# Carrying the row maxima of an attention kernel: copies out, the step's loads, copies in, and no wait for their landing

## The chip, the cores and the metric

One core of a Trainium2 chip runs the whole program. The metric is the device time of one execution in microseconds (us). TensorE (PE in the profile) multiplies, VectorE (DVE) reduces, ScalarE (ACT) takes exponentials, GpSimd (POOL) does small elementwise work and the gathers, and SyncE (SP) does nothing but wait on semaphores and issue DMAs.

## The reference, cut to what matters

The input is 4 batches of 1,024 tokens of 128 floats. Three blocks follow one another; each adds to the tokens. Blocks 1 and 3 are the same feed-forward block, with 16-head attention inside it and a mixture of 8 experts behind; block 2 is attention with a bias by relative position.

```python
x = x + 0.5 * _L0_ffn_ref(_layernorm(x), ...)     # attention, then top-1 of 8 experts
x = x + _L0_attn_ref(_layernorm(x), ...)          # attention with a relative position bias
x = x + 0.5 * _L0_ffn_ref(_layernorm(x), ...)

scores = jnp.einsum('bhqd,bhkd->bhqk', q, k) * scale      # heads of 8 dimensions
scores = scores + compute_bias(N, N, rel_bias_table)      # block 2 alone
attn = jax.nn.softmax(scores, axis=-1)                    # subtracts each row's maximum
out = jnp.einsum('bhqk,bhkd->bhqd', attn, v)
```

What matters here is the softmax: each query's row of scores needs the maximum over all keys before its exponentials are taken.

## The kernel before, in words

**Units and steps.** Attention is cut into units of four heads of one batch: 3 blocks x 4 batches x 4 quads = 48 units (`UNITS`). A unit has 16 steps (`UNIT_STEPS`), 8 tiles of keys for each half of 512 queries, so there are 768 steps (`STEPS`) and 96 halves. Every engine's program is one loop over the steps, written out by hand; each engine runs its own list in order and meets the others at semaphores.

**Two passes over the scores.** Queries and keys are split into three half-precision parts, 24 rows a head. TensorE first computes the scores with queries on the partitions (`pe_max`, L1044), and VectorE takes maxima along the row (`dve_max`, L1422; L1427 where the bias is added). This pass runs ahead of the second by 13 steps (`LAG` = 3). Then TensorE computes the scores again with keys on the partitions (`pe_score`, L1076), with 27 rows instead of 24: the three more rows of `q_staged` hold the negated maximum of each query in three parts, and so the maximum is subtracted by the matmul itself. ScalarE takes the exponentials (L1309), TensorE multiplies them with the values (L1113).

**The carry of the maxima.** The maxima of a half are ready in `max_turned` (VectorE, L1465) at step 4 of a unit for its own second half, and at step 12 for the next unit's first half; they are wanted at step 8 and at step 16. GpSimd splits them into three parts (`pool_parts`, L823 to L833, semaphore `max_parts`). SyncE carries them, in `carry_max`: it waits for `max_parts`, issues four DMAs to the DRAM tensor `neg_max` (L590, semaphore `max_out`), waits for their landing, issues three DMAs from there into the three rows of `q_staged` (L594, semaphore `max_rows`), and waits for their landing too. TensorE has its own wait for `max_rows` before the first score matmul of a half, in `pe_score`.

**SyncE's other work.** SyncE's list is one queue of 2,330 entries. In step order: at steps 4 and 12 the carry; then `pace`, which holds SyncE until TensorE has computed the first score tile of this step; then the loads of the unit after next, of the near bias and of the strips, where the step number is in one of these lists:

```python
UNIT_LOADS, NEAR_LOADS, STRIP_LOADS = (3, 5, 6, 7, 8, 9, 10, 14), (0, 1, 2, 3, 6, 7, 8, 9), (10, 11, 14, 15)
```

then `sp_between`: in some steps the stores of new queries and keys to DRAM (`store_parts`, L644, semaphore `p_stored`), of head outputs (L655) and their loads (L666, L667), the weights of the experts (`load_w1` L703, `load_w2` L713, each behind a register load of the expert's number, L693), their tokens (L688) and the store of what the experts give (`store_tokens`, L719). Units 16 and 24 are "late units": the eight loads of each (`load_unit`, L564 to L572) are issued together at step 14 of unit 14 and of unit 22, two steps behind the `store_parts` that writes their last input, and `load_unit` waits for the landing of that store (`p_stored`, L564). ScalarE's copy of an expert output (`m_out`, L1406) waits until the store before it has landed (`m_stored`).

Of the kernel before, what the change touches and what calls it, by code (L numbers as in the profile page):

```python
# [20 lines left out]
KT = N // P  # L21
# [6 lines left out]
MAX_ROWS = 3  # L28
# [38 lines left out]
LAG = 3  # L67
# [9 lines left out]
UNITS = BLOCKS * QUADS  # L77
# [221 lines left out]
def stages(nc, k, x, out):  # L299
# [9 lines left out]
    max_parts, max_out, max_rows = k.sem("max_parts"), k.sem("max_out"), k.sem("max_rows")  # L309
# [115 lines left out]
    def stage_of(u):  # L425
        return u // (B * QUADS)

    def is_mid(u):
        return stage_of(u) == 1
# [61 lines left out]
    def load_first(sp):  # L491


        tokens = x.rearrange("b (t p) c -> p (b t) c", p=P)
        for dst, src in (
            (k.x[:, 0:4, :], tokens[:, 0:4, :]), (k.ident[:, :], c["ident"]), (aff1[:, :], w["ffn"]["ln1"]),
            (w_qkv[False][:, :, :], w["ffn"]["qkv"]), (k.x[:, 4:8, :], tokens[:, 4:8, :]),
        ):
            sp.dma_start(dst, src).then_inc(first_in, 16)

    def load_tables(sp):


        for dst, src in ((w_qkv[True][:, :, :], w["mid"]["qkv"]), (table, c["table"]), (near_onehot, c["near_onehot"]), (onehot, c["onehot"]),
                         (table_row[:, :], c["table"].rearrange("b h -> (b h)").unsqueeze(0))):
            sp.dma_start(dst, src).then_inc(tables_in, 16)
# [14 lines left out]
    def load_others(sp):  # L521


        tokens = x.rearrange("b (t p) c -> p (b t) c", p=P)
        sp.dma_start(k.x[:, KT:, :], tokens[:, KT:, :]).then_inc(x_in, 16)
# [54 lines left out]
    def load_strips(sp, u, j):  # L580

        sp.dma_start(strips[u % 2][:, j, :], k.strips[u % QUADS * 4 + j]).then_inc(strips_in[u % 2], 16)

    def carry_max(sp, u, half):

        sp.wait_ge(max_parts, u * 2 + half + 1)
        first = 0 if is_mid(u) else 1
        by_block = k.max_dram.rearrange("s v j (t g c) -> g (j t) s v c", t=4, g=4)
        for g in range(4):
            sp.dma_start(by_block[g][:, :, first:, :], row_parts[g * 32:g * 32 + 16, :, first:, :]).then_inc(max_out, 16)  # L590
        sp.wait_ge(max_out, (u * 2 + half + 1) * 64)

        for s in range(MAX_ROWS):
            sp.dma_start(k.qst[u % STAGED][MAX_AT + s::HEAD_ROWS, first:, half * HALF:(half + 1) * HALF],  # L594
                         k.max_dram[s, first:, :, :].rearrange("v j n -> j v n")).then_inc(max_rows, 16)
        sp.wait_ge(max_rows, (u * 2 + half + 1) * MAX_ROWS * 16)

    def shear_near(sp, quad, piece):

# [1144 lines left out]
    with nc.Block() as block:  # L1744
        @block.sync
        def _(sp):
            load_first(sp)
            load_tables(sp)
            load_weights(sp)
            for key in FIRST:  # L1750
                store_parts(sp, *key)
            for u in range(2):
                for piece in range(len(UNIT_LOADS)):
                    load_unit(sp, u, piece)
            store_bias(sp)
            load_others(sp)
            store_zeros(sp)
            carry_max(sp, 0, 0)
            for step in range(LAST_STEP):
                u, t = divmod(step, UNIT_STEPS)  # L1760
                if u < UNITS:
                    if t == 0 and u < UNITS - 1:
                        if u:
                            sp.wait_ge(scored, seat["exp", u - 1, EXP_TILES - 1] + 1)
                    if t == LAG + 1:
                        carry_max(sp, u, 1)
                        if u + 2 < UNITS and is_mid(u + 2) and not is_mid(u):
                            sp.wait_ge(strips_cut, QUADS * STRIP_CUTS * 16)
                            sp.wait_ge(near_kept, QUADS * 8 * 16)
                    if t == LAG + KT + 1 and u + 1 < UNITS:  # L1770
                        carry_max(sp, u + 1, 0)
                    pace(sp, step)
                    for late in LATE_UNITS:
                        if step == project_step(1, batch_of(late), 1) + STORE_SINCE + 2:
                            for piece in range(len(UNIT_LOADS)):
                                load_unit(sp, late, piece)
                    if u + 2 < UNITS and u + 2 not in LATE_UNITS and t in UNIT_LOADS:
                        load_unit(sp, u + 2, UNIT_LOADS.index(t))
                    if u + 1 < UNITS and is_mid(u + 1) and t in NEAR_LOADS:
                        load_near(sp, u + 1, NEAR_LOADS.index(t))  # L1780
                    if u + 2 < UNITS and is_mid(u + 2) and t in STRIP_LOADS:
                        load_strips(sp, u + 2, STRIP_LOADS.index(t))
                sp_between(sp, step)
            sp.wait_ge(weights_in, 11 * 16)
            sp.wait_ge(finished, (B + 1) * 16)
# [169 lines left out]
```

## Time and profile before

| what | us |
| --- | --- |
| median of three runs | 2430.72 (2418.65 to 2435.77) |
| the profiled execution, its own time | 2413.76 |
| its span, first to last instruction | 2411.9 |
| TensorE busy in it | 2125.8 |
| VectorE busy in it | 1933.1 |
| ScalarE busy in it | 1894.6 |

The profile is of one execution, whose time lies 17 us below the median of the runs. Busy times of different engines overlap. SyncE issues DMAs and is not counted as busy; in the timeline its issues are the rows with SPq, and the time of such a row is how long the issue took, not the transfer.

### The profile page before, as it was taken

The page shows a single profiled execution, that of the slowest core. Times are in us where ns is not written, and L with a number is a line of the kernel's source. Part 1 is how long each engine was busy: PE and PEld are TensorE (multiplying, and loading weights), DVE is VectorE, ACT ScalarE, POOL GpSimd, SP SyncE. Part 2 cuts the span into 40 slices and gives each one's busy share as a digit, 9 for nine tenths or more (in the row PEclk, how much of TensorE's full clock was granted, in tenths as well). Part 3 has the DMA queues.
Part 4 walks back from the last instruction along what each step waited for, and adds up shares of the span by engine and source line. Part 5 has one row for each costly group of instructions (what it writes and reads, how often), then busy time and mean ns, then how long its engine had stood idle before and what let it go on. Part 6 is the DMA issues. An engine that isn't in the chain of part 4 may idle for free. (4 is left out here: it accounts for less than half of the span.)

```text
span 2411.9 us, 59685 instructions
## 1 busy us (share of the span) xinstructions
PE 2125.8 (88%) x22882; PEld 772.6 (32%) x22882; DVE 1933.1 (80%) x3219; ACT 1894.6 (79%) x3553; POOL 769.1 (32%) x1167
## 2 busy tenths in 40 slices
PE   5899888989988999999899999999889888997965
PEld 2222221226422333542233233222222222542255
DVE  6989898995688997568888998999989988578410
ACT  1688798888878877888778888888979878887822
POOL 1352523430443432033333023022071223052362
PEclk7899898899989999999999999999989989998987
DMA  3324422134403435552433333111101103531365
GB/s 101 89 84 136 122 61 72 43 86 132 121 17 87 114 89 156 172 146 67 118 95 100 88 98 93 44 34 44 29 19 42 37 14 103 153 84 43 81 186 137
DMA packets 265567, 213.36 MB, mean 88 GB/s; under 512 B 64241, under 2 KB 219761, under 8 KB 265250
## 3 DMA queue, kind: packets, MB, share of 16 engines
q1 hardware_dynamic: 254018, 201.15, 29.9%
q0 software_dynamic: 11264, 8.40, 2.0%
q8 instruction: 180, 2.95, 0.5%
q14 instruction: 105, 0.86, 0.1%
HBM read 159.62 MB, written 59.77 MB: 91 GB/s over the span
## 5 line engine op out<-in xcount | busy, mean ns | idle before, releaser
L1309 ACT ACTIVATE probs<-psum 128x512 f32<-128x512 f32 x3072 | 1615.5, 602 | 284.8 <-PE psum L1076 176.3
L1422 DVE TENSOR_REDUCE maxes<-psum 128x2 f32<-128x1024 f32 x1216 | 1420.7, 1215 | 231.2 <-PE psum L1044 226.6
L1113 PE MATMUL psum<-probs,v_ones 128*9 128x256 f32 (+1 forms) x11520 | 978.3, 413 | 0.1
L1076 PE MATMUL psum<-q_staged,k_staged 27*128 27x512 f16 x3072 | 799.8, 399 | 46.2 <-DMA q_staged<-neg_max 19.8
L1044 PE MATMUL psum<-k_staged,q_staged 24*128 24x512 f16 x3072 | 624.2, 403 | 158.9 <-DVE maxes L1422 121.7
L1427 DVE CUSTOM_DVE_ANT_0 biased<-psum,strips 128x512 bf16<-128x512 f32 x640 | 407.6, 685 | 80.1 <-PE psum L1044 65.8
L1044 PEld LDWEIGHTS psum<-k_staged,q_staged 24*128 24x128 f16 x3072 | 146.0, 92 | 884.4 <-DVE maxes L1422 519.5
L1076 PEld LDWEIGHTS psum<-q_staged,k_staged 27*128 27x128 f16 x3072 | 225.6, 91 | 174.6 <-ACT probs L1309 84.5
L1113 PEld LDWEIGHTS psum<-probs,v_ones 128*9 128x9 f32 x11520 | 172.4, 89 | 324.2 <-issue 232.9
L825 POOL TENSOR_SCALAR max_rest<-max_turned 128x32 f32<-128x32 f32 x96 | 28.3, 294 | 646.2 <-DVE max_turned L1465 643.9
L969 POOL DMA_INDIRECT x_tokens<-expert_out,rows x64 | 100.8, 1575 | 68.1 <-DMA expert_out<-m_out 50.7
L823 POOL TENSOR_SCALAR max_rest<-max_turned,far_bias_rows 128x32 f32<-128x32 f32 x32 | 12.9, 404 | 343.2 <-DVE max_turned L1465 343.2
L1096 PE MATMUL psum<-near,ident_near 64*64 64x256 f16 (+4 forms) x2560 | 120.5, 256 | 0.0
L1245 PE MATMUL psum<-m_yt,m_w 128*128 128x128 f32 x816 | 105.4, 289 | 10.4 <-ACT m_yt L1387 10.3
L843 POOL TENSOR_TENSOR o_heads_t<-values,weight_recips 128x512 f32<-128x512 f32 x24 | 30.5, 1272 | 251.7 <-DMA weight_recips<-recips 251.6
L1245 PEld LDWEIGHTS psum<-m_yt,m_w 128*128 128x128 f32 x816 | 99.4, 201 | 21.9 <-ACT m_yt L1387 12.8
L1256 PE MATMUL psum<-m_w,m_hidden 128*128 128x128 f32 x816 | 99.5, 279 | 0.0
L1256 PEld LDWEIGHTS psum<-m_w,m_hidden 128*128 128x128 f32 x816 | 94.2, 193 | 11.6 <-ACT m_hidden L1392 9.5
L958 POOL DMA_INDIRECT sorted_tokens<-o_zn,rows x64 | 63.0, 984 | 88.4 <-PE psum L1076 58.1
L1392 ACT ACTIVATE m_hidden<-psum 128x512 f32<-128x512 f32 x102 | 57.3, 596 | 23.6 <-PE psum L1245 22.7
L1096 PEld LDWEIGHTS psum<-near,ident_near 64*64 64x64 f16 x2560 | 46.5, 105 | 73.1 <-issue 73.1
L1406 ACT ACTIVATE m_out<-psum 128x384 f32<-128x384 f32 x34 | 16.7, 490 | 54.2 <-PE psum L1256 34.6
(167 smaller groups left out, 1306.5 us busy)
## 6 DMA issues: line engine op xcount, KB each, us to landing
m_w<-in_w SPq DMA_DIRECT2D x204, 256.0 KB, 3.3
near<-bias_near SPq DMA_DIRECT2D x128, 160.0 KB, 3.0
strips<-bias_strips SPq DMA_DIRECT2D x64, 288.0 KB, 3.1
k_staged<-k_parts SPq DMA_DIRECT2D x192, 48.0 KB
heads<-heads_t SPq DMA_DIRECT2D x384, 18.0 KB
m_y<-sorted_tokens SPq DMA_DIRECT2D x34, 192.0 KB, 3.6
expert_out<-m_out SPq DMA_DIRECT2D x34, 192.0 KB, 3.2
q_staged<-q_parts SPq DMA_DIRECT2D x128, 48.0 KB
```

What stands on the lines that cost most here:

```text
L958: pool.indirect_dma_start(out=k.sorted[p], out_offset=bass.IndirectOffsetOnAxis(ap=rows[p][:, t:t + 1], axis=0), in_=zn[:, t, :], in_offse ...
L969: pool.indirect_dma_start(out=k.x[:, b * KT + t, :], out_offset=None, in_=k.moved[at % 2], in_offset=bass.IndirectOffsetOnAxis(ap=rows[at ...
L1044: last = pe.matmul(slots[at % 2][:, s, :], k.qst[u % STAGED][rows_, 1, qtile * P:(qtile + 1) * P], k.kst[u % STAGED][rows_, chunk * HALF:( ...
L1076: mm_ = pe.matmul(bank[:, :], k.kst[p][rows_, kt * P:(kt + 1) * P], queries, start=True, stop=not biased_)
L1096: mm_ = pe.matmul(bank[keys * P // 2:(keys + 1) * P // 2, lo - half * HALF:hi - half * HALF], ident_near[rows_, rows_], near[u % 2][rows_, ...
L1113: last = pe.matmul(heads_bank[32 * j:32 * j + VC, columns], k.v[:, batch_of(u) * KT + kt, u % QUADS * 4 + j, :], probs[:, step % 3 * 4 + j ...
L1245: last = pe.matmul(bank[:, q * P:(q + 1) * P], w1[done % 2][r][:, q * P:(q + 1) * P], y_t[:, r * P:(r + 1) * P], start=True, stop=True)
L1256: last = pe.matmul(bank[:, r * P:(r + 1) * P], hidden[r][:, q * P:(q + 1) * P], w2[done % 2][r][:, q, :], start=q == 0, stop=q == 3)
L1309: act.activation(probs[:, step % 3 * 4 + e % 4, :], bank[:, :], ACT.Exp, scale=unscale[is_mid(u)]).then_inc(taken, 1)
L1392: act.activation(hidden[r][:, :], bank[:, :], ACT.Gelu_apprx_tanh).then_inc(taken, 1)
L1422: dve.reduce_max(maxes[u % 2][:, half, 2 * i:2 * i + 2, t, chunk], slot, AX.X).then_inc(drained, 1)
L1427: last = dve.tensor_tensor_reduce(out=biased[:, at % 2 * 2 + s, :], in0=slot[:, s, :], in1=strips[u % 2][:, 2 * i + s, first:first + HALF] ...
```

## The change

`carry_max` is cut in two. `carry_out` waits for `max_parts` and issues the four DMAs to DRAM; ahead of that it now waits for `max_rows` of the half before. `carry_in` waits for `max_out` and issues the three DMAs into `q_staged`; the wait for their landing that stood behind them is gone. In steps 4 and 12 `carry_out` stands where `carry_max` stood, and `carry_in` stands behind `pace` and behind the step's loads, ahead of `sp_between`. The carry of the very first half stands as it did, both parts in a row.

```diff
-    def carry_max(sp, u, half):
+    def carry_out(sp, u, half):
+        if u * 2 + half:
+            sp.wait_ge(max_rows, (u * 2 + half) * MAX_ROWS * 16)
         sp.wait_ge(max_parts, u * 2 + half + 1)
         first = 0 if is_mid(u) else 1
         by_block = k.max_dram.rearrange("s v j (t g c) -> g (j t) s v c", t=4, g=4)
         for g in range(4):
             sp.dma_start(by_block[g][:, :, first:, :], row_parts[g * 32:g * 32 + 16, :, first:, :]).then_inc(max_out, 16)
+
+    def carry_in(sp, u, half):
+        first = 0 if is_mid(u) else 1
         sp.wait_ge(max_out, (u * 2 + half + 1) * 64)
         for s in range(MAX_ROWS):
             sp.dma_start(k.qst[u % STAGED][MAX_AT + s::HEAD_ROWS, first:, half * HALF:(half + 1) * HALF],
                          k.max_dram[s, first:, :, :].rearrange("v j n -> j v n")).then_inc(max_rows, 16)
-        sp.wait_ge(max_rows, (u * 2 + half + 1) * MAX_ROWS * 16)
...
-            carry_max(sp, 0, 0)
+            carry_out(sp, 0, 0)
+            carry_in(sp, 0, 0)
...
                     if t == LAG + 1:
-                        carry_max(sp, u, 1)
+                        carry_out(sp, u, 1)
                         if u + 2 < UNITS and is_mid(u + 2) and not is_mid(u):
                             sp.wait_ge(strips_cut, QUADS * STRIP_CUTS * 16)
                             sp.wait_ge(near_kept, QUADS * 8 * 16)
                     if t == LAG + KT + 1 and u + 1 < UNITS:
-                        carry_max(sp, u + 1, 0)
+                        carry_out(sp, u + 1, 0)
                     pace(sp, step)
...
                     if u + 2 < UNITS and is_mid(u + 2) and t in STRIP_LOADS:
                         load_strips(sp, u + 2, STRIP_LOADS.index(t))
+                    if t == LAG + 1:
+                        carry_in(sp, u, 1)
+                    if t == LAG + KT + 1 and u + 1 < UNITS:
+                        carry_in(sp, u + 1, 0)
                 sp_between(sp, step)
```

No other engine's list changes, and in SyncE's list no DMA changes its place: neither 4 nor 12 is in a list of loads. What moves is waits. The rows below are SyncE's, and a wait is written at the first instruction behind it. signal21 is `max_parts`, signal22 `max_out`, signal23 `max_rows`, signal40 is `scored` (the semaphore of `pace`), signal41 tells how many score banks ScalarE has emptied (the store of an expert's output waits for it), signal70 and signal71 are the splitting and the storing of new queries and keys.

Step 4 of unit 43, second half, where an expert's output is stored next; before:

```order
L703 DMA m_w_0_2<-in_w 128x512
L590 DMA neg_max<-max_parts 16x3x32 [waits signal21]
L590 DMA neg_max<-max_parts 16x3x32 x3
L594 DMA q_staged<-neg_max 4x512 [waits signal22]
L594 DMA q_staged<-neg_max 4x512 x2
L719 DMA expert_out<-m_out 128x3x128 [waits signal41,signal40,signal23]
L693 TENSOR_LOAD tile_expert [waits signal41,signal82]
```

The same place now:

```order
L709 DMA m_w_0_2<-in_w 128x512
L593 DMA neg_max<-max_parts 16x3x32 [waits signal21,signal23]
L593 DMA neg_max<-max_parts 16x3x32 x3
L601 DMA q_staged<-neg_max 4x512 [waits signal22,signal40]
L601 DMA q_staged<-neg_max 4x512 x2
L725 DMA expert_out<-m_out 128x3x128 [waits signal41]
L699 TENSOR_LOAD tile_expert [waits signal41,signal82]
```

The store of the expert's output has lost the wait for `max_rows`, which the next half's first copy out has now; the wait of `pace` has moved from the store to the first copy in.

Step 12 of unit 14, where the last input of late unit 16 is stored; before:

```order
L594 DMA q_staged<-neg_max 4x512 [waits signal22]
L594 DMA q_staged<-neg_max 4x512 x2
L644 DMA q_parts<-p_part 128x2x512 [waits signal70,signal40,signal23]
L644 DMA q_parts<-p_part 128x512
L644 DMA k_parts<-p_part 128x2x512
L644 DMA k_parts<-p_part 128x512
L570 DMA q_staged<-q_parts 24x2x1024 [waits signal71,signal40]
```

The same place now:

```order
L601 DMA q_staged<-neg_max 4x512 [waits signal22,signal40]
L601 DMA q_staged<-neg_max 4x512 x2
L650 DMA q_parts<-p_part 128x2x512 [waits signal70]
L650 DMA q_parts<-p_part 128x512
L650 DMA k_parts<-p_part 128x2x512
L650 DMA k_parts<-p_part 128x512
L570 DMA q_staged<-q_parts 24x2x1024 [waits signal71,signal40]
```

The four stores follow the copies in with no wait for their landing between them; the late unit's loads keep their wait for the stores.

## Rows read from the trace of the kernel before

**Rows 1.** The page's first part: busy time, share of the span, instructions.

```profile
PE 2125.8 (88%) x22882; PEld 772.6 (32%) x22882; DVE 1933.1 (80%) x3219; ACT 1894.6 (79%) x3553; POOL 769.1 (32%) x1167
```

**Rows 2.** SyncE's waits: line waited at, what ended it: us in total, times, longest.

```profile
SPq L590 <- POOL max_parts L833: 314.5, 67, 10.0
...
SPq L567 <- DMA q_staged<-neg_max: 79.2, 65, 1.6
```

**Rows 3.** TensorE's waits, same columns.

```profile
PE psum L1044 <- DVE maxes L1422: 121.7, 317, 5.2
...
PE psum L1076 <- DMA q_staged<-neg_max: 19.8, 22, 3.1
...
PE psum L1044 <- DMA k_staged<-k_parts: 6.2, 2, 4.2
...
PE psum L1076 <- ACT m_out L1406: 4.4, 3, 1.8
```

**Rows 4.** Timeline around one carry: start, length, engine, instruction, idle before it.

```profile
1508.63 0.59 PE L1076 MATMUL psum<-q_staged,k_staged 27*128 27x512 f16 x2
...
1508.92 0.20 DVE L1465 STREAM_TRANSPOSE max_turned<-row_max 128x32 f32<-128x32 f32 x1
...
1511.39 1.73 SPq L590 DMA_DIRECT2D neg_max<-max_parts  x4
...
1514.22 1.66 SPq L594 DMA_DIRECT2D q_staged<-neg_max  x3
...
1517.28 0.90 SPq L644 DMA_DIRECT2D q_parts<-p_part  x2
```

**Rows 5.** The chain that ended last, at 1515 and 2058 us: start, length, what.

```profile
1515.37 1.89 DMA q_staged<-neg_max
...
2058.64 1.81 DMA q_staged<-neg_max
...
2060.47 2.06 DMA expert_out<-m_out
```

**Rows 6.** TensorE's timeline, the three rows that waited for the expert output's copy.

```profile
605.95 0.78 PE L1076 MATMUL psum<-q_staged,k_staged 27*128 27x512 f16 x2 [1.83 <-ACT m_out L1406]
...
1018.02 0.78 PE L1076 MATMUL psum<-q_staged,k_staged 27*128 27x512 f16 x2 [1.64 <-ACT m_out L1406]
...
2063.17 0.87 PE L1076 MATMUL psum<-q_staged,k_staged 27*128 27x512 f16 x2 [0.88 <-ACT m_out L1406]
```

**Rows 7.** Timeline around the loads of the two late units, SyncE and TensorE.

```profile
753.59 1.57 SPq L594 DMA_DIRECT2D q_staged<-neg_max  x3
756.39 1.29 SPq L644 DMA_DIRECT2D q_parts<-p_part  x2
...
761.21 0.31 SPq L570 DMA_DIRECT2D q_staged<-q_parts  x1
...
767.43 0.39 PE L1044 MATMUL psum<-k_staged,q_staged 24*128 24x512 f16 x2 [4.24 <-DMA k_staged<-k_parts]
...
1182.45 0.39 PE L1044 MATMUL psum<-k_staged,q_staged 24*128 24x512 f16 x2 [1.92 <-DMA k_staged<-k_parts]
```

**Rows 8.** Timeline of two late carries: SyncE's issues and TensorE's wait.

```profile
404.19 0.43 SPq L667 DMA_DIRECT2D values<-heads  x1
404.66 1.83 SPq L590 DMA_DIRECT2D neg_max<-max_parts  x4
...
410.90 0.61 PE L1076 MATMUL psum<-q_staged,k_staged 27*128 27x512 f16 x2 [3.10 <-DMA q_staged<-neg_max]
...
936.79 1.85 SPq L590 DMA_DIRECT2D neg_max<-max_parts  x4
...
943.89 0.39 PE L1076 MATMUL psum<-q_staged,k_staged 27*128 27x512 f16 x2 [1.41 <-DMA q_staged<-neg_max]
```

**Rows 9.** SyncE's timeline around the carry at 1164 us, which has gathers beside it.

```profile
1164.06 1.73 SPq L590 DMA_DIRECT2D neg_max<-max_parts  x4
1168.87 1.66 SPq L594 DMA_DIRECT2D q_staged<-neg_max  x3
```

## The prediction

> **What bounds the kernel now.** I read the page first. TensorE is busy for 2125.8 us of 2411.9 (88%), VectorE and ScalarE for about 80% each [rows 1]: no engine is free enough that another could be called the bound, and what is to be won is idle time of TensorE. So I read TensorE's waits next [rows 3]. Most of its idle time is VectorE's doing (121.7 us, L1422), and the change does not touch that. Three kinds of wait do lie near the change: 19.8 us in 22 places for the maxima (`q_staged<-neg_max`), 6.2 us in two places for keys of a new unit, 4.4 us in three places for ScalarE's copy of an expert's output. Then I read SyncE's waits [rows 2]: the instruction behind the copies in waits for their landing, 1.2 us each (79.2 us in the 65 places where it is L567; in most others another line stands there). Against this, SyncE stands idle for 314.5 us at L590 alone because GpSimd has no new maxima yet. SyncE has slack in most halves, so most of the time given back to it is only waited out a little further on. I then followed the timeline from each of the 96 carries to the next, to find the places where it is not.
>
> **What the change removes: the wait for the landing.** At one carry the third copy in has been issued at 1514.22 + 1.66 = 1515.88, and SyncE's next issue comes at 1517.28: 1.4 us [rows 4]. Over the carries this gap is 1.2 to 1.5 us; I take 1.3. Two parts of the gain can be excluded at once. The maxima themselves do not come sooner: in rows 4 the way from VectorE's turn (1508.92) over GpSimd, the issue of four copies (1.73 us), their landing (1514.22) and the three copies in (1.66 us) has the same links as before, and TensorE waits for `max_rows` by itself. And no load is issued earlier than the copies in: neither step 4 nor step 12 has one.
>
> What comes 1.3 us sooner is everything behind the copies in until SyncE next waits for another engine. It counts in three kinds of place:
>
> 1. *The store of an expert's output.* At 2058.64 + 1.81 = 2060.45 the landing of the copies in lets SyncE go on, it issues the store (L719), this lands 2.06 us later, and ScalarE's next output copy has waited for it; this stands on the chain that ended last [rows 5]. ScalarE's wait reaches TensorE in three places, for 1.83, 1.64 and 0.88 us [rows 6]. Each has a carry just ahead of the store. The gain is 1.3, 1.3 and, since no more is there, 0.9: 3.5 us. What is late next is TensorE's own work, in which these stretches are dense.
> 2. *The late units.* SyncE issues the stores of new queries and keys (L644) at 756.39, 1.23 us behind the end of the copies in (753.59 + 1.57 = 755.16); the late unit's loads wait for these stores and start at 761.21, and TensorE, which had waited 4.24 us, starts at 767.43 [rows 7]. All links follow each other, so the 1.2 us passes through. The second place, with a wait of 1.92 us at 1182.45, has the same form. Together 2.5 us. VectorE waits for strips right behind, but these are issued behind the same loads and move with them.
> 3. *Carries that start late.* At 404.66 and 936.79 the first copy out follows another DMA issue by 0.04 us (404.19 + 0.43 = 404.62, and the same at the other): SyncE came from a backlog that it had worked off with next to no rest since the carry before, and TensorE then waited 3.10 and 1.41 us for the maxima [rows 8]. Starting the backlog 1.3 us sooner gives 1.3 us at each: 2.6 us. Seven more carries start over 0.1 us after their maxima are there, but TensorE waits behind only one of them, at 237 us, where SyncE has all but caught up with `pace` on the way; I add 0.4 us for it, the bounds being 0 and 1.3.
>
> Gains: 3.5 + 2.5 + 2.6 + 0.4 = 9.0 us.
>
> **What it adds: the wait of `pace` between copies out and copies in.** It asks for the first score tile of the step. This tile's matmuls stand right behind the maxima's matmuls of the step in TensorE's list, and VectorE's turn, from which the carry begins, comes only after these maxima. In rows 4 it is done by 1508.63 + 0.59 = 1509.22 at the latest, and the copies in go out at 1514.22, five microseconds later. The wait is checked while SyncE stands waiting for the landing of the copies out anyway. Cost 0. If that cover were gone, each carry would start its copies in late, and TensorE pays at each of the 22 places.
>
> **What it adds: the wait for the last half's `max_rows` ahead of the copies out.** The landing it asks for is eight steps old. It is checked ahead of the wait for `max_parts`, in which SyncE stands idle. Cost 0; where the carry is late, 0.05 us from the usual gap between issues in rows 8. One carry, at step 4 of unit 14, also gets the two waits for the strips and the near bias in front of its copies in; both were met hundreds of microseconds before.
>
> **What it brings together: other transfers under the landing of the copies in.** The next DMA is issued at once now, and its bytes move while the maxima land. The trace before never shows this order, so I bound it. From below: 0, as the copies in stand ahead in the same queue; a gain is excluded, since nothing that was ahead of them is taken away. From above: the copies out at 1164.06, with four gathers of GpSimd issued beside them, landed 1168.87 - 1164.06 - 1.73 = 3.08 us behind the last issue, where those of rows 4 took 1514.22 - 1511.39 - 1.73 = 1.10 us [rows 9]: 2 us more. Nearer to the case here are copies in with expert weights of 256 KB moving in their own queue, as in rows 5: the last copy lands 1.81 us from its issue, and at the place of rows 4, where none move, it takes 1.89 us [both in rows 5]. No lengthening shows, so I stay near the lower end: 0.05 us in 22 places, 1.1 us.
>
> The Trainium skill ("DMA: Bandwidth & Descriptors", section "Latency and other measured facts") speaks against the change at this point: it gives the access time of HBM as 0.2 us on average and 2 us under high load, and calls it the main part of a DMA's fixed cost. By that rule in full the time would be that of rival B below; the 2 us of rows 9 agree with its upper figure, for traffic from another queue. The same page's section "Queues, rings and completion order" says that a semaphore's increment waits only for earlier writes of its engine, which would leave later loads without effect and the sum at 9.0.
>
> **The sum.** 9.0 - 1.1 = 7.9, so 8 us. The profiled execution took 2413.76 us and would take 2405.8. The median of the runs is 2430.72, 17 us above it; the same 8 us off that is 2422.7, and I predict 2422. That is 0.33%. A measurement of this kernel can tell about 1%, or 24 us, from no change.
>
> **The rivals.**
>
> *A, more relief than I count.* If each of the 19.8, 6.2 and 4.4 us of waits near the change [rows 3] hung on SyncE and vanished, 30.4 us would go: 2430.72 - 30.4 = 2400. For it: SyncE is dense with DMA issues in the expert stretches. Against it: in 19 of the 22 waits for the maxima the copies out had started within 0.1 us of `max_parts`, so these hang on the length of the carry, which stays.
>
> *B, slower: contention under the landing.* The DMA behind the copies in lengthens their landing by the 2 us of rows 9 at the 22 places where TensorE already waits. 22 x 2 = 44 us less the 9 gained: 2430.72 + 35 = 2466. It decides as soon as the landing grows by more than 9.0/22 = 0.4 us. For it: the following DMA can be a 256 KB store of small packets (rows 4, rows 7). Against it: the follower is mostly a single load of 48 KB, and in five expert places it is a register load, which moves nothing for 1 us.
>
> *C, the change does nothing.* No load falls between the copies, so the overlap in its name does not occur; if `pace` or another wait simply takes up the 1.3 us everywhere, also in the three kinds of place, the time stays at 2431. For it: SyncE's idle 314.5 us. Against it: the chain of rows 5 has the removed wait on it.
>
> **How the numbers follow.** My forecast 0.60, C 0.22, A 0.09, B 0.09. Forecast and C both lie within 1%. A reaches the bound of 1% only with almost everything, and I give 0.06 to faster; B's mild forms stay within 1%, and I give 0.06 to slower. Within 1%: 0.88. The range takes the forecast, C and the spread of the medians, for which the three runs give 12 us below and 5 us above: from 2402, where A begins, to 2444, where B's mild forms end.
>
> **What would show it.** Right: SyncE's wait "<- DMA q_staged<-neg_max" gone from the instruction behind the copies in, and its waits for `max_parts` longer by near the same sum (100 us or more); TensorE's waits for ScalarE's `m_out` near 1 us in total instead of 4.4, those for `k_staged` near 3.7 instead of 6.2, the two waits of rows 8 near 1.8 and 0.1. Its other waits for the maxima as before. Wrong: landing of the copies in at TensorE more than 1.9 us behind their last issue (B); the wait of `pace` showing at the copies in for tens of microseconds; or VectorE's and TensorE's busy times changed, which nothing here touches.

## The result, and the profile after

The changed kernel takes 2410.99 us (median of 20 runs), against 2426.65 us for the kernel before in the same comparison (20 runs). The ratio is 0.9963, with a 95% interval of [0.9945, 0.9981]: 9 us less, where 8 were forecast. This ratio is not the quotient of the two medians; by the medians alone it would be 15.7 us (0.9935). I go by the ratios throughout. They leave out slowed executions, of which the experiments below have two (4908.72 us with the wait gone at ten carries, 2442.12 us with the loads on the path). It is a small gain, within the 1% that I had called no change, but the interval excludes 1.

The page after: TensorE, VectorE and ScalarE have the busy times of [rows 1] within 0.5%, so the work is the same and the question is idle time.

```profile
span 2413.2 us, 59759 instructions
...
PE 2134.8 (88%) x22882; PEld 768.8 (32%) x22882; DVE 1929.9 (80%) x3219; ACT 1894.8 (79%) x3553; POOL 769.2 (32%) x1167
```

Its span is 1.3 us longer than that of before, though the ratio says 9 us shorter. The granted TensorE clock of the two profiled executions is 0.937 after and 0.940 before, and over the runs here with a clock of 0.92 or more the time rises by about 1.5 us when this clock is 0.001 lower. So two spans can't be compared for 8 us; waits can.

SyncE's waits after (line, what ended it, us in total, times, longest). Lines behind `carry_in` are six higher than before; the copies out are L593 instead of L590, the copies in L601 instead of L594.

```profile
SPq L589 <- POOL max_parts L839: 456.9, 87, 10.0
SPq L598 <- DMA neg_max<-max_parts: 111.2, 90, 2.8
SPq L572 <- PE psum L1082: 107.3, 69, 4.3
...
SPq L567 <- PE psum L1082: 75.9, 78, 4.0
...
SPq L601 <- PE psum L1082: 14.6, 34, 0.6
```

The wait `<- DMA q_staged<-neg_max` of [rows 2] is gone: no row of the view names it any more. Over all lines it was 114.2 us in 94 places. The 456.9 us at L589 are not to be set against the 314.5 us of [rows 2] alone, because in the view of before the same wait stands at two lines. The other one, and one line of `pace` in the same view:

```profile
SPq L586 <- POOL max_parts L833: 127.7, 19, 9.3
...
SPq L572 <- PE psum L1076: 93.5, 74, 4.3
```

Added up over all lines, SyncE's waits for `max_parts` went from 442.2 to 458.8 us, only 16.6 us more. Its waits that end with a matmul of TensorE, as `pace` does, went from 388.1 to 514.5 us, 126.4 us more. So most of what SyncE got back it now waits out at `pace`.

The 14.6 us that the view puts down to `pace` at the copies in (L601) are hardly a wait. The issue of the first copy in takes 0.54 us (median) both before and after, with `pace` there or not, and the view counts a score tile that ends while this issue runs.

TensorE's waits after, to be read against [rows 3]:

```profile
PE psum L1050 <- DVE maxes L1428: 116.4, 296, 5.4
...
PE psum L1082 <- DMA q_staged<-neg_max: 17.8, 22, 2.9
...
PE psum L1082 <- ACT m_out L1412: 2.1, 2, 1.2
...
PE psum L1050 <- DMA k_staged<-k_parts: 2.0, 1, 2.0
```

The waits near the change went from 19.8, 4.4 and 6.2 us to 17.8, 2.1 and 2.0. The rows of TensorE's timeline between 73 and 2290 us that have idle time ahead of them add up to 187.7 us before (419 rows) and 177.9 after (414 rows): 9.8 us less. I use this sum for the experiments too, as it hangs less on the clock than the time does.

The expert store of [rows 5], in SyncE's timeline after:

```profile
2055.89 1.61 SPq L601 DMA_DIRECT2D q_staged<-neg_max  x3
2057.55 0.44 SPq L725 DMA_DIRECT2D expert_out<-m_out  x1
```

The store follows the third copy in by 2057.55 - 2055.89 - 1.61 = 0.05 us; it was 1.35 us. The late unit of [rows 7] after, SyncE's rows and then TensorE's:

```profile
755.52 1.57 SPq L601 DMA_DIRECT2D q_staged<-neg_max  x3
757.13 1.62 SPq L650 DMA_DIRECT2D q_parts<-p_part  x2
...
762.21 0.31 SPq L570 DMA_DIRECT2D q_staged<-q_parts  x1
...
768.26 0.39 PE L1050 MATMUL psum<-k_staged,q_staged 24*128 24x512 f16 x2 [2.01 <-DMA k_staged<-k_parts]
```

From the first copy in to the unit's first load it was 761.21 - 753.59 = 7.62 us and is 762.21 - 755.52 = 6.69. TensorE waits 2.01 us where it waited 4.24.

### The profile page after: what moved, and what is told of

It is laid out like the page before. It is cut to its first block and busy times, and to the rows that moved or that the text cites. A ratio compares the mean times of both kernels' runs of the same rounds, so it can differ in the third digit from the quotient of the medians.

```text
span 2413.2 us, 59759 instructions
## 1 busy us (share of the span) xinstructions
PE 2134.8 (88%) x22882; PEld 768.8 (32%) x22882; DVE 1929.9 (80%) x3219; ACT 1894.8 (79%) x3553; POOL 769.2 (32%) x1167
## 5 line engine op out<-in xcount | busy, mean ns | idle before, releaser
L1082 PE MATMUL psum<-q_staged,k_staged 27*128 27x512 f16 x3072 | 808.5, 402 | 48.1 <-ACT probs L1315 17.9
L1322 ACT ACTIVATE heads_t<-psum 128x512 f32<-128x512 f32 x96 | 58.2, 606 | 0.1
```

What stands on the lines that cost most here:

```text
L1082: mm_ = pe.matmul(bank[:, :], k.kst[p][rows_, kt * P:(kt + 1) * P], queries, start=True, stop=not biased_)
L1322: act.activation(heads_t[:, :], heads_bank[:, :], ACT.Copy).then_inc(heads_sb, 1)
```

## The experiments

All were timed against the kernel before. Two runs repeat the change and undo its main part, two ask at which carries it counts, the rest price the single parts of the carry. A carry's number is twice its unit plus its half.

**The changed kernel again, as a yardstick beside the next three.**

> The changed kernel once more, as the yardstick of this chip. Theory (SyncE's relief at few places): 0.996 of before, TensorE's waits for m_out near 2 us and for k_staged near 2 us in total. Rival (the gain is a luckier granted clock): ratio anywhere from 0.993 to 1.003, and at equal granted clock the spans of both kernels are the same.

Measured: 2414.83 us, ratio 0.9968 [0.9942, 0.9993]. The gain repeats. The idle sum is 182.9 us. Against the 177.9 of the first profile this shows that one profile's sum is good to some 5 us.

**The wait for the landing put back, all else as changed.**

```diff
         # end of carry_in
+        sp.wait_ge(max_rows, (u * 2 + half + 1) * MAX_ROWS * 16)
```

> The changed kernel with the wait for the landing of the copies in put back right behind them; pace stays between the copies. Theory: all of the gain goes, 0.999 to 1.002 of before, and TensorE's waits for m_out (4.4 us) and k_staged (6.2 us) are those of before. Rival, that the gain comes from the place of pace or from the clock: 0.996 as the changed kernel.

Measured: 2428.76 us, ratio 1.0028 [1.0002, 1.0053]. The gain is gone, and the rows of before are back. SyncE's waits in this kernel (two rows), then TensorE's (three):

```profile
SPq L589 <- POOL max_parts L840: 441.8, 86, 10.5
...
SPq L567 <- DMA q_staged<-neg_max: 80.1, 63, 1.4
```

```profile
PE psum L1083 <- DMA q_staged<-neg_max: 19.3, 24, 2.9
...
PE psum L1083 <- ACT m_out L1413: 5.8, 5, 2.9
PE psum L1051 <- DMA k_staged<-k_parts: 4.5, 2, 3.6
```

The removed wait is therefore the cause of the gain. By this pair it is worth 1.0028 - 0.9968 = 0.006 of the time, 14 us with some 8 us of uncertainty; a kernel below prices the same wait at 10 us. That it is worth more than the whole change brings is thus not shown. What is left here, +0.28%, or 7 us, falls to the rest of the change, or to chance.

**The wait gone only at the ten carries that my prediction needs, and gone only at the other 86.** The ten are those ahead of the expert stores, the late units and the late carries.

```diff
+        if u * 2 + half not in (7, 15, 24, 30, 37, 39, 40, 46, 87, 88):
+            sp.wait_ge(max_rows, (u * 2 + half + 1) * MAX_ROWS * 16)
```

> The wait stays gone behind ten of the 96 carries (numbers 7, 15, 24, 30, 37, 39, 40, 46, 87, 88, counted from 0, two a unit), and is put back behind the other 86. Theory that only the three kinds of place count: 0.996 to 0.997 of before, 7 to 9 us gained, with m_out and k_staged waits as in the changed kernel. Rival, that relief is spread over all carries: about a tenth of the gain, 0.9995.

> The mirror of the run before: the wait is put back behind those ten carries and stays gone behind the other 86. Theory: no gain, 0.999 to 1.001 of before, m_out and k_staged waits as before (4.4 and 6.2 us). Rival, relief spread over all carries: nine tenths of the gain, 0.9965.

Measured: 2421.24 us, 0.9981 [0.9959, 1.0003], with the wait gone at the ten; 2419.12 us, 0.998 [0.9961, 0.9999], with it kept at the ten ("not in" made "in"). The ends are 0.9968 and 1.0028. Neither of my theories fits: each kernel alone has some four fifths of the way from the one end to the other (0.0047 and 0.0048 of 0.006), which together is more than the whole. With intervals of 0.002 to either side the times don't divide the gain between the ten and the other 86.

TensorE's idle time says more. I added it up from the maxima of each carry (the end of `max_parts`) to those of the next, in the three kernels with the wait (before, the one with all waits kept, the one with an extra wait below; idle sums 187.7, 195.6, 185.1, mean 189.5) and in six without (the changed kernel twice, and the four below that change only waits or `pace`; mean 180.7). The difference is 8.8 us. In six stretches every kernel with the wait lies above every one without, and the means differ by 1.6 us behind carry 40, 1.5 behind 22, 1.5 behind 16, 1.4 behind 24, 1.0 behind 8 and 0.9 behind 87. The late units' stretches (behind 30 and 46) give 1.0 us each, with overlap. All of these but carry 22 are places of the prediction. With three kernels against six, chance alone would part about one stretch in 84 in this way, so among 96 one such stretch means little. One stretch is worse in every kernel without the wait, behind carry 88, by 1.3 us: TensorE's wait for `m_out` that this row of the changed kernel shows.

```profile
2099.57 0.78 PE L1082 MATMUL psum<-q_staged,k_staged 27*128 27x512 f16 x2 [1.16 <-ACT m_out L1412]
```

The two kernels of this section test the places one by one. Idle time in us, the two groups first (lowest to highest), then the kernel with the wait gone at the ten, then the one with it kept at the ten:

| stretch behind carry | with the wait | without | gone at the ten | kept at the ten |
| --- | --- | --- | --- | --- |
| 8 | 4.0 to 4.6 | 2.5 to 3.9 | 3.6 | 4.2 |
| 16 | 6.5 to 7.4 | 5.1 to 6.1 | 4.9 | 7.0 |
| 24 | 1.1 to 1.8 | 0 | 0 | 0.4 |
| 87 | 0.8 to 0.9 | 0 | 0 | 0.7 |
| 88 | 0 to 0.9 | 1.2 to 2.4 | 0.4 | 1.8 |
| 40 | 1.6 to 2.9 | 0 to 1.1 | 0.8 | 0.8 |
| 22 | 2.9 to 3.2 | 1.3 to 1.7 | 1.8 | 1.9 |
| 30 | 6.1 to 7.2 | 4.4 to 6.9 | 6.4 | 6.3 |
| 46 | 1.8 to 3.2 | 1.5 to 2.2 | 2.3 | 2.2 |

Behind 8, 16, 24 and 87 the relief goes with the ten, as the prediction had it (at 24 and 87 with a part of it left where the wait is kept). Behind 40 it is there although the wait is kept at 39 and 40, and behind 22, 30 and 46 the two kernels don't differ, so there nothing shows that the ten do it. The loss behind 88 goes with the other 86: it is there where the relief behind 87 is mostly not, and all but absent where that relief is whole. All these are single profiles. The idle sums of the two kernels, 185.0 us (gone at the ten) and 187.9 (kept at the ten), lean to the ten, but by less than two profiles of one kernel differ. What part the other 86 have in the gain stays open.

**The copies in ahead of `pace` and of the step's loads, the landing still waited for only at the next carry.**

```diff
                         carry_out(sp, u, 1)
+                        carry_in(sp, u, 1)
...
                     pace(sp, step)
...
-                    if t == LAG + 1:
-                        carry_in(sp, u, 1)
```

> The changed kernel with the copies in directly behind the copies out again, ahead of the wait of pace and the step's loads; the landing of the copies in is still waited for only ahead of the next copies out. Theory P: the 4 us by which the kernel with the landing wait kept stood over the kernel before come from what stands between the copies (pace, and each carry 0.05 us longer). Then this kernel gains them back: ratio to before 0.9945 to 0.995 against 0.996 to 0.997 of the changed kernel, and the copies in are issued 1.04 us behind the landing again, not 1.09. Theory N (my prediction's cost of 0 for pace): same as the changed kernel, 0.9965.

Measured: 2413.89 us, 0.9968 [0.994, 0.9995]; the gap from the landing of the copies out to the copies in has a median of 1.09 us over 96 carries (before 1.09, changed 1.14). This is theory N: `pace` between the copies costs 0.05 us a carry and nothing that the time shows.

**The wait ahead of the copies out taken to a step in which nothing hangs on it.** As the kernel above, with the `max_rows` wait moved from `carry_out` to behind `pace` of steps 2 and 10.

> As the kernel without pace between, and the wait for the last half's max_rows is taken from ahead of the copies out to behind pace of the step ahead of them (steps 2 and 10). Theory W: a wait that is long met still takes 0.05 us on the carry's path when it stands right ahead of max_parts; then the copies out start 0.03 us behind their releaser instead of 0.08 and the ratio is 0.001 lower than with it (0.9935 to 0.9945). Theory N: no difference beyond the noise of 0.0015.

Measured: 2409.82 us, 0.996 [0.9937, 0.9982]. The copies out start 0.03 us behind GpSimd's maxima (median), as before, where they start 0.07 us behind in the changed kernel. Against the kernel above the time moves by 0.0008, inside the noise. This kernel differs from the one before by a single thing: the wait for the landing stands in a later step instead of behind the copies in. So 0.996 is the price of the removed wait by itself, 10 us (4 to 15 by the interval), with neither `pace` between the copies nor a second wait ahead of them.

**That wait added to the kernel before, alone.**

```diff
     def carry_max(sp, u, half):
         ...
+        if u * 2 + half:
+            sp.wait_ge(max_rows, (u * 2 + half) * MAX_ROWS * 16)
```

> The kernel before with one more wait alone, for the last half's max_rows ahead of the copies out; it is always met, since the kernel before waits for the same landing behind its copies in. Theory W: 0.05 us at each carry on the way to the maxima, at some 22 places where TensorE waits for them: +1 us, ratio 1.0005; a ratio of 1.0015 (4 us) would put all of the unexplained cost on this wait. Theory P: 1.000, and the cost lies in what stands between the copies.

Measured: 2426.1 us, 1.0015 [0.9995, 1.0035], with the copies out 0.05 us later at each carry (median 0.073 against 0.027). The median asks for 4 us, the interval allows nothing, and TensorE's idle sum, 185.1 against 187.7 us, shows no loss. Inconclusive by itself; the kernel without this wait, below, bears on it.

**Ten met waits between the landing and the copies in.**

```diff
         sp.wait_ge(max_out, (u * 2 + half + 1) * 64)
+        for _ in range(10 if u * 2 + half else 0):
+            sp.wait_ge(max_out, (u * 2 + half) * 64)
```

> The changed kernel with ten more waits between the landing of the copies out and the copies in, each long met, to measure the price of the carry's path: by 0.05 us each the carries get 0.5 us longer. If TensorE pays at the 22 places where it already waits for the maxima: +11 us on the changed kernel, ratio 1.001, and its waits for the maxima rise from 17.8 to some 29 us. If more places come up (those where the maxima now land just in time): more than that, 1.003. If the carries had slack: 0.9965 as the changed kernel.

Measured: 2414.41 us, 0.9978 [0.9956, 1.0], and the landing gap stays at its median of 1.14 us. The edit didn't do what it was for. The ten waits became five instructions of two waits each at 95 carries (60234 instructions instead of 59759, 475 more), and the trace shows them ahead of the landing, not behind it. The six wait instructions of the carry at 1901.86 us (count, then shortest, median and longest in ns, then first and last start):

```profile
L600 SPq EVENT_SEMAPHORE  x6: 17/28/706, 1903.6 to 1903.9; - x6
```

Five pass within 0.3 us, and the sixth stands for 0.71 us until the landing. At 93 of 95 carries it is the same, with 0.31 us (median) from the first start to the last. So the ten waits did take time, but under a wait that ended later anyhow, and as a price of the path this run says nothing.

**The `max_rows` wait ahead of the copies out left away.** It isn't needed, because `pace` asks for a later result of the same landing.

```diff
     def carry_out(sp, u, half):
-        if u * 2 + half:
-            sp.wait_ge(max_rows, (u * 2 + half) * MAX_ROWS * 16)
```

> The changed kernel without the wait for the last half's max_rows ahead of the copies out. It isn't needed: pace of the step before asks for a score tile of that half, and TensorE makes it only behind max_rows. Theory W (the wait alone cost 4 us in the kernel before with it added): the copies out start 0.03 us behind their releaser and the ratio goes down by 0.001 to 0.0016 against the changed kernel, to 0.995. Theory N: no more than 1 us, 0.9965, and the 4 us of that run were something else.

Measured: 2411.77 us, 0.9952 [0.9931, 0.9973]. The start is back at 0.03 us. The median is 0.0011 under the changed kernel's, the intervals overlap widely, and the idle sum is 177.8 us against its 177.9 and 182.9. So the 4 us of the extra wait aren't confirmed. TensorE's waits for the maxima are less in this profile, 13.2 us in 18 places, against 17.8 in 22 and 19.0 in 25 in the two profiles of the changed kernel.

**Two loads of every unit truly between the copies.** In the kernel as changed no load of a unit stands in steps 4 and 12, the steps of the carries.

```diff
-UNIT_LOADS, ... = (3, 5, 6, 7, 8, 9, 10, 14), ...
+UNIT_LOADS, ... = (4, 5, 6, 7, 8, 9, 12, 14), ...
```

> The changed kernel with two loads of every unit moved from steps 3 and 10 to steps 4 and 12, where they are issued between the copies out and the copies in, so that the overlap of which the change speaks takes place. Theory O (overlap for nothing): the issue of 0.3 to 0.4 us lies under the 1.1 us for which SyncE waits for the copies out; the copies in still go out 1.1 us behind the last copy out, and the ratio is that of the changed kernel or up to 0.001 lower. Theory B (contention, my rival): the load's bytes lengthen the landing of the copies out or in by 0.4 to 2 us, TensorE's waits for the maxima rise from 17.8 to 26 us or more, ratio 1.000 or above.

Measured: 2410.88 us, 0.9949 [0.9925, 0.9972]. A carry in SyncE's timeline of this kernel:

```profile
1507.40 1.73 SPq L593 DMA_DIRECT2D neg_max<-max_parts  x4
1509.22 0.34 SPq L572 DMA_DIRECT2D q_staged<-q_parts  x1
1510.21 1.66 SPq L601 DMA_DIRECT2D q_staged<-neg_max  x3
```

The load's issue, 0.34 us, lies inside the wait, and the copies in still start 1510.21 - 1507.40 - 1.73 = 1.08 us behind the copies out. TensorE's waits for the maxima in this kernel and SyncE's wait for the landing:

```profile
PE psum L1082 <- DMA q_staged<-neg_max: 18.2, 22, 2.6
```

```profile
SPq L601 <- DMA neg_max<-max_parts: 68.2, 85, 2.6
```

22 places and 18.2 us, against 22 and 17.8; SyncE's idle wait fell from 111.2 to 68.2 us because it works meanwhile. This is theory O. The gap's median over all carries is 1.09 us, as before: the wait of `pace` now stands at the load and not at the copies in. The contention of theory B doesn't show with the load's bytes moving under the copies out.

**The same two loads, behind the wait for the landing.**

```diff
         sp.wait_ge(max_out, (u * 2 + half + 1) * 64)
+        if step is not None:
+            ...                                       # unit v = step // UNIT_STEPS + 2, unless it is late
+                load_unit(sp, v, UNIT_LOADS.index(t))
```

> The same two loads, but issued behind the wait for the copies out and ahead of the copies in: every carry becomes 0.35 to 0.4 us longer, which prices the carry's path. If TensorE pays only at the 22 places where it waits for the maxima already: +8 us on the kernel with the loads between the copies, waits for the maxima 26 us. If halves that now just come in time pay too: 12 us or more. If the carry has slack: no difference between the two.

Measured: 2426.64 us, 0.9995 [0.9969, 1.002]. The same carry, in SyncE's timeline, and TensorE's waits:

```profile
1507.95 1.73 SPq L593 DMA_DIRECT2D neg_max<-max_parts  x4
1510.81 0.31 SPq L572 DMA_DIRECT2D q_staged<-q_parts  x1
1511.16 1.66 SPq L605 DMA_DIRECT2D q_staged<-neg_max  x3
```

```profile
PE psum L1086 <- DMA q_staged<-neg_max: 25.6, 30, 2.9
```

The gap is 1511.16 - 1507.95 - 1.73 = 1.48 us, 0.40 more (the medians are 1.47 and 1.09). TensorE's waits for the maxima rise by 7.4 us, and 8 places come up in addition to the 22; its whole idle sum rises from 175.5 to 184.2 us. The ratios differ by 0.0046, 11 us, with some 8 us of uncertainty. This is the price of the carry's path: 0.4 us on each of 96 carries costs 7 to 11 us, about 20 to 30 us for each us. If this price holds for smaller steps too, the 0.05 us of one more wait is worth 1 to 1.4 us, which is an estimate that no run here can tell from nothing.

**Both together: loads between the copies, no `max_rows` wait.**

> The kernel with two loads of every unit between the copies (0.9949), and without the wait for max_rows ahead of the copies out (0.9952 by itself). The candidate for the fastest version. If the price of the carry's path is 0.4 us for some 8 to 11 us, the 0.05 us of this wait are worth 1 to 1.4 us: ratio 0.994 to 0.995, which can't be told from 0.9949. If the wait alone cost 4 us, as its addition to the kernel before seemed to: 0.993.

Measured: 2400.34 us, 0.9918 [0.9885, 0.9951]. TensorE's waits near the carry in it:

```profile
PE psum L1080 <- DMA q_staged<-neg_max: 12.5, 16, 2.3
...
PE psum L1048 <- DMA k_staged<-k_parts: 3.8, 1, 3.8
```

No wait for `m_out` is left, and 16 places wait for the maxima instead of 22 (18 without the `max_rows` wait alone). The median is lower than either edit gives alone, and lower than I expected. This kernel beats the one before beyond doubt. Against the changed kernel the two intervals still touch ([0.9945, 0.9981]), so by how much it is faster than that one stays open. Its profiled execution had a granted clock of 0.946, the highest of the profiles here, so its span of 2397.0 us says little. And its idle sum is 178.5 us, no less than the 175.5 and 177.8 us of the two edits alone, so the waits don't show that the two together give more.

## Why the prediction was right, and where it was not

*The direction, size and mechanism: right.* SyncE's wait for the landing was worth removing, and putting it back takes the gain away (0.9968 to 1.0028). The time is 9 us less for the 8 forecast. That this is so close is in part luck: the gains I had counted came to less than their 9.0 us, a gain that I hadn't counted and a contention of 1.1 us that didn't come made up for it, and by the medians the distance is 15.7 us.

*Term 1, the expert stores, 3.5 us: the gain was there, with a loss beside it.* [Rows 6] had 1.83, 1.64 and 0.88 us. The first and third are gone and the second is 0.96, but 1.16 us stand at 2099 us where before had none: 2.2 us net. Over the nine profiles the three places give 1.4 + 1.6 + 0.9 = 3.9 us, less the 1.3 at 2099: 2.6. I had no term for a loss. It is not the relief of 2063 us coming back, since the kernel with the wait gone at the ten has that relief whole and only 0.41 us at the later place; its cause is open. At 1018 us the relief was there too, but the two kernels with ten carries don't tie it to the carries that I named.

*Term 2, the late units, 2.5 us: less, and not tied to its place.* The waits shrank from 6.2 to 2.0 us in the two profiles compared, but that flatters: without the wait they are 2.0 to 4.7 us in eight profiles, mean 3.3, with it 6.2, 4.5 and 4.5, mean 5.1; with the loads on the path they are 4.8. That makes 1.8 us between the means, but the ranges overlap, and the two kernels with ten carries, one without the wait at these places and one with it, both have 4.0 us.

*Term 3, late carries, 2.6 + 0.4 us: the sum held, the places less.* The carry at 936 us now starts on time and the 1.41 us of [rows 8] are gone, but in the two other kernels with the wait this stretch had only 0.4 and 0.2 us of idle time: what I had read was one execution's accident. The carry at 404 us, SyncE's rows and TensorE's, after:

```profile
404.59 0.43 SPq L673 DMA_DIRECT2D values<-heads  x1
405.12 1.78 SPq L593 DMA_DIRECT2D neg_max<-max_parts  x4
...
411.09 0.61 PE L1082 MATMUL psum<-q_staged,k_staged 27*128 27x512 f16 x2 [2.87 <-DMA q_staged<-neg_max]
```

The copies out start 3.59 us behind their maxima instead of 4.87, the 1.3 us I counted on, yet TensorE waits 2.87 us instead of 3.10. The rest shows one wait earlier: TensorE's wait for VectorE three microseconds before was 2.35 us and is 1.25, and the whole stretch gave 1.5 us over the nine profiles. With 0.3 at 936 us and 1.0 behind carry 8 that is 2.8 us. One reading here was wrong without effect on the sum: two carries, not one, get the waits for the strips and the near bias in front of their copies in, at step 4 of units 14 and 15.

*"It counts in three kinds of place": the step that fell short.* The terms as measured give 2.6 + 1.8 + 2.8 = 7.2 us of the 8.8. The 1.5 us behind carry 22, at 541 us, were in no term: there the trace of before puts 1.56 us down to ScalarE (L1309) and 0.68 us to the maxima, and I had followed neither back to SyncE. The two kernels with ten carries lie between the groups there, at 1.8 and 1.9 us, so what brought it is open, as is whether more is missing from my list.

*The added waits, cost 0: the reason was wrong, the size small.* I had each of them checked while SyncE stands waiting for something later anyhow. In the trace it is the other way round: the awaited event ends an instruction of its own, and the added wait is checked behind it, at the copy (shown in the last section). Each carry became 0.1 us longer (start 0.03 to 0.07, landing gap 1.09 to 1.14 us). By the price from the loads on the path that is 2 to 3 us in all, an estimate, which is hidden in the noise of the single experiments; I had it at 0. The 4 us that the extra wait suggested when it was added were not found when it was taken away. These 2 to 3 us can be a part of the 7 us left over in the kernel with the landing wait kept; the rest may be chance and is open.

*The order of loads and copies.* I had noted that no load falls between the copies. That is right for a unit's loads, and with two moved there the time is 0.9949 against 0.9963: the overlap has no price that shows.

*The signs that I had named.* The wait for the landing is gone, and TensorE's waits moved near the way I said: `m_out` 2.1 us where I said 1, `k_staged` 2.0 in this profile and 3.3 on average where I said 3.7, the two of [rows 8] 2.87 and none where I said 1.8 and 0.1. One sign failed: the waits for `max_parts` were to grow by 100 us or more and grew by 16.6, since SyncE meets `pace` before it comes to the next maxima.

*Rival B, contention, fell.* The landing of the copies in reached TensorE 1.40 us behind their last issue (median over the 22 places) before and after, at most 1.50 before and 1.74 after; with the landing wait kept, where SyncE issues nothing behind them, the longest is 1.82. The rule of the Trainium skill ("DMA: Bandwidth & Descriptors", section "Latency and other measured facts"), that HBM's access takes 2 us under high load, didn't decide here, since the median shows no such growth. What the Trainium skill says in the section "Queues, rings and completion order" of the same page, that a semaphore's increment lands behind the earlier writes of its engine, fits: later DMAs didn't lengthen the landing. My own term of 1.1 us for contention had nothing behind it either. Landings do differ from place to place whatever the order: the copies out took 1.5 us or more at 17 of the 96 carries before, such as 2057.49 - 2053.24 - 1.75 = 2.50 us at this carry of [rows 5], with no gather near. SyncE's timeline before:

```profile
2053.24 1.75 SPq L590 DMA_DIRECT2D neg_max<-max_parts  x4
2057.49 1.63 SPq L594 DMA_DIRECT2D q_staged<-neg_max  x3
```

*Rival A* would have needed the 19.8 us for the maxima to go: 17.8 stand. *Rival C*, no effect, is excluded by the interval and by the kernel with the wait kept. Its mechanism was right nearly everywhere, though: in place of the 114.2 us for landings SyncE waits 126.4 us more for TensorE's matmuls, `pace` above all, and 16.6 us more for `max_parts`, and the program gains 9 us.

## What to carry to other kernels

A wait for a landing that another engine asks for too doesn't belong behind the issue; put it where its result is next overwritten, or leave it out if a later result already implies it. Price the path and the slack separately: here 0.4 us of DMA issue was free ahead of the landing wait and cost 7 to 11 us behind it, though it is the same instruction two places apart. And when slack is handed to an issuing queue, most of it is waited out at that queue's next wait: here the queue got back 114 us and the program 9. What counts is which consumers sat waiting for the queue, and one trace alone doesn't tell: taking the wait out at some places and not at others confirmed four of mine and left the rest open.

## What the hardware showed that I had not expected

Here a second wait on SyncE's DMA made an instruction of its own, and which of the two waits stood in it decided the price. In the changed kernel the wait for `max_parts` and the wait for the landing of the copies out each stand in such an instruction (L589 and L598; L589 is also the line that the view of waits names), and the copies issue behind them, at 75 and at 93 of these 95 carries with the added wait:

```profile
L589 SPq EVENT_SEMAPHORE  x95: 17/17/28, 87.4 to 2263.6; - x95
```

```profile
L598 SPq EVENT_SEMAPHORE  x95: 17/17/28, 90.3 to 2266.4; - x95
```

Each takes 17 ns (median), and as it ends only with the awaited event, the copy behind it starts 0.05 us later than a copy that holds this wait itself. Ten waits in five instructions that stood ahead of the event took 0.31 us and moved nothing. The source's order didn't tell which it would be: there the wait for `max_rows` stands ahead of the one for `max_parts`, and the ten behind the one for the landing.

In every profile but that of the kernel before, TensorE has 5.5 to 8.7 us of idle time between 73 and 2290 us that the profile ascribes to no releaser, against 0.2 us before. In this row of the kernel as changed it is real, since ScalarE stands idle for 1.35 us beside it until TensorE's scores come:

```profile
920.89 0.39 PE L1082 MATMUL psum<-q_staged,k_staged 27*128 27x512 f16 x1 [1.06 <-issue]
```

Most of the others stand where before had a wait for another engine of the same length, so they are a matter of the label. What stops the engines at 920 us is open.
